# LayerNorm and shift of a feed-forward stage: the centring as one matmul, the affine part folded elsewhere, and the table loads and a copy placed on another engine's time

## The edit

The mean is no longer made and then subtracted: one matmul with the matrix I - 1/128 gives the centred values in PSUM, and ScalarE's square and VectorE's normalisation read them there. LN's scale is multiplied in the same operation as the inverse deviation. LN's shift goes through W1 into the first bias: six matmuls of one column with W1 as the weights, at the head of TensorE's program of the stage, and two small additions on VectorE. `shifted` is formed straight from PSUM and the old `y`, and `y` itself is updated behind it, in one operation over all columns, with the pad column masked in `shifted` separately. The variance moves to the unused columns of the banks of the centred values. The GELU table has an explicit load after the last Exp, and the table of Ln and Exp is loaded after the last GELU in place of the load at the head of the next attention. The upper half of `ys` is copied by ScalarE instead of VectorE.

```diff
@@ -74,7 +74,7 @@
 
 V_COLS = 32
 
-CONSTS = (("ident", P), ("ones_mean", P), ("ones_head", P), ("pair_sum", 2), ("causal", 2 * P), ("iota8", 8),
+CONSTS = (("ident", P), ("ones_mean", P), ("centre", P), ("ones_head", P), ("pair_sum", 2), ("causal", 2 * P), ("iota8", 8),
           ("base_tab", 4 * WIN))
 
 
@@ -1192,7 +1192,8 @@
                 rows = slice(0, 64) if t == 0 else slice(64, P) if t == UNITS else slice(0, P)
                 act.copy(r.attn[rows, t % UNITS, 0:nq], o_ps[rows, 0:nq]).then_inc(sem.out_copied, 1)
 
-            act.preload_act_table_set("natural_log_exp_and_others")
+            if l == 0:
+                act.preload_act_table_set("natural_log_exp_and_others")
             for t in STEPS:
                 if t >= 1:
                     copy_out(t - 1)
@@ -1343,22 +1344,29 @@
     first = WIN - lay.out
     HALVES = [slice(first + h * n, first + (h + 1) * n) for h in range(2)]
 
-    out_ps, mean_ps, var_ps = r.banks[0], (r.banks[7], r.banks[6]), (r.banks[0], r.banks[5])
-    gate_ps, value_ps, down_ps = r.banks[1:4], r.banks[4:7], (r.banks[7], r.banks[0])
+    out_ps, down_ps = r.banks[0], (r.banks[7], r.banks[0])
+    centred_ps = [bank[:, 0:n] for bank in (r.banks[7], r.banks[6])]
+    var_ps = [bank[:, BT // 2:BT // 2 + n] for bank in (r.banks[7], r.banks[6])]
+    gate_ps, value_ps = r.banks[1:4], r.banks[4:7]
+    bias_ps = r.banks[5][:, BT // 2:BT // 2 + 6]
 
     with nc.Block() as block:
 
         @block.tensor
         def _(pe):
             for h in range(2):
-                pe.wait_ge(sem.ffn_shifted, 4 * l + 2 * h + 2)
-                pe.matmul(mean_ps[h][:, 0:n], r.ones_mean[:, :], r.shifted[:, h, 0:n], start=True, stop=True, skip_group_check=True
-                          ).then_inc(sem.mean_made, 1)
-
-            pe.wait_ge(sem.residual_added, 3 * l + 3)
+                for m, (f, size) in enumerate(MID):
+                    i = 3 * h + m
+                    mm = pe.matmul(bias_ps[0:size, i:i + 1], r.w1[s][:, h * INNER2 + f:h * INNER2 + f + size], r.ln_gb[:, l, 1:2],
+                                   start=True, stop=True, skip_group_check=True)
+            mm.then_inc(sem.bias_turned, 1)
+            for h in range(2):
+                pe.wait_ge(sem.ffn_shifted, 5 * l + 3 + 2 * h)
+                pe.matmul(centred_ps[h], r.centre[:, :], r.shifted[:, h, 0:n], start=True, stop=True, skip_group_check=True
+                          ).then_inc(sem.centred, 1)
             for h in range(2):
                 pe.wait_ge(sem.centred_squared, 2 * l + h + 1)
-                pe.matmul(var_ps[h][:, 0:n], r.ones_mean[:, :], r.centred_sq[:, h, 0:n], start=True, stop=True, skip_group_check=True
+                pe.matmul(var_ps[h], r.ones_mean[:, :], r.centred_sq[:, h, 0:n], start=True, stop=True, skip_group_check=True
                           ).then_inc(sem.variance_made, 1)
             for h in range(2):
                 pe.wait_ge(sem.ffn_normed, 2 * l + h + 1)
@@ -1367,14 +1375,13 @@
                         if h:
 
                             pe.wait_ge(sem.gated if gate else sem.gate_applied, 6 * l + m + 1)
-                        elif m == 1 and not gate:
-
-                            pe.wait_ge(sem.logged, 2 * l + 2)
+                        elif m == 2 and not gate:
+
+                            pe.wait_ge(sem.ffn_normed, 2 * l + 2)
                         pe.matmul(banks[m][0:size, 0:n], r.w1[s][:, gate * INNER2 + f:gate * INNER2 + f + size],
                                   r.normed[:, h, 0:n], start=True, stop=True, skip_group_check=True).then_inc(made, 1)
 
-            pe.wait_ge(sem.centred, 2 * l + 2)
-            pe.wait_ge(sem.logged, 2 * l + 2)
+            pe.wait_ge(sem.residual_added, l + 1)
             for h in range(2):
                 for m, (f, size) in enumerate(MID):
                     pe.wait_ge(sem.gate_applied, 6 * l + 3 * h + m + 1)
@@ -1386,33 +1393,39 @@
         def _(dve):
 
             dve.wait_ge(sem.projected_out, l + 1)
-            for h, cols in enumerate((slice(first - 1, HALVES[0].stop), HALVES[1])):
-                at = slice(cols.start - lay.start, cols.stop - lay.start)
-                to = y[:, 1 + cols.start:1 + cols.stop]
-                dve.tensor_tensor(to, out_ps[:, at], to, ALU.add).then_inc(sem.residual_added, 1)
-                dve.wait_ge(sem.residual_added, 3 * l + 1 if h == 0 else 3 * l + 3)
+            for h, cols in enumerate(HALVES):
+                for rows, back in ((slice(0, 64), 0), (slice(64, P), 1)):
+                    at = slice(cols.start - back - lay.start, cols.stop - back - lay.start)
+                    dve.tensor_tensor(r.shifted[rows, h, 0:n], out_ps[rows, at], y[rows, 1 + cols.start - back:1 + cols.stop - back], ALU.add
+                                      ).then_inc(sem.ffn_shifted, 1)
                 if h == 0:
-                    hide_pad(dve, r, sem.residual_added)
-                    dve.wait_ge(sem.residual_added, 3 * l + 2)
-                cols = HALVES[h]
-                dve.tensor_copy(r.shifted[0:64, h, 0:n], y[0:64, 1 + cols.start:1 + cols.stop]).then_inc(sem.ffn_shifted, 1)
-                dve.tensor_copy(r.shifted[64:128, h, 0:n], y[64:128, cols]).then_inc(sem.ffn_shifted, 1)
-            for h in range(2):
-                dve.wait_ge(sem.ffn_shifted, 4 * l + 2 * h + 2)
-                dve.wait_ge(sem.mean_made, 2 * l + h + 1)
-                dve.tensor_tensor(r.centred[:, h, 0:n], r.shifted[:, h, 0:n], mean_ps[h][:, 0:n], ALU.subtract).then_inc(sem.centred, 1)
+
+                    dve.wait_ge(sem.ffn_shifted, 5 * l + 2)
+                    pad = max(0, WIN - OWN - 1 - first)
+                    own = WIN - OWN + 1 - first
+                    hidden = r.shifted[:, 0, pad:own]
+                    dve.tensor_tensor(hidden, hidden, r.keep[:, 3 - (own - pad):3], ALU.mult).then_inc(sem.ffn_shifted, 1)
+
+            dve.wait_ge(sem.ffn_shifted, 5 * l + 5)
+            to = y[:, first:1 + WIN]
+            dve.tensor_tensor(to, out_ps[:, first - 1 - lay.start:WIN - lay.start], to, ALU.add).then_inc(sem.residual_added, 1)
+            dve.wait_ge(sem.bias_turned, l + 1)
+            for rows, part in ((P, slice(0, 2)), (MID[2][1], slice(2, 3))):
+                dve.tensor_tensor(r.bias1[0:rows, :].rearrange("p (h m) -> p h m", h=2)[:, :, part],
+                                  bias_ps[0:rows, :].rearrange("p (h m) -> p h m", h=2)[:, :, part],
+                                  r.b1[0:rows, l, :].rearrange("p (h m) -> p h m", h=2)[:, :, part], ALU.add).then_inc(sem.bias_summed, 1)
             for h in range(2):
                 dve.wait_ge(sem.inverse_std, 2 * l + h + 1)
-                dve.tensor_tensor(r.scaled[:, h, 0:n], r.centred[:, h, 0:n], r.inv_std[:, h, 0:n], ALU.mult).then_inc(sem.scaled, 1)
-                dve.wait_ge(sem.scaled, 2 * l + h + 1)
-                dve.tensor_scalar(r.normed[:, h, 0:n], r.scaled[:, h, 0:n], r.ln_gb[:, l, 0:1], r.ln_gb[:, l, 1:2], ALU.mult, ALU.add
-                                  ).then_inc(sem.ffn_normed, 1)
+                dve.scalar_tensor_tensor(r.normed[:, h, 0:n], centred_ps[h], r.ln_gb[:, l, 0:1], r.inv_std[:, h, 0:n], ALU.mult, ALU.mult
+                                         ).then_inc(sem.ffn_normed, 1)
+            dve.wait_ge(sem.bias_summed, 2 * l + 2)
             for h in range(2):
                 for m, (f, size) in enumerate(MID):
                     dve.wait_ge(sem.gated, 6 * l + 3 * h + m + 1)
                     dve.wait_ge(sem.value_made, 6 * l + 3 * h + m + 1)
-                    dve.scalar_tensor_tensor(r.inner[0:size, h, m, 0:n], value_ps[m][0:size, 0:n], r.b1[0:size, l, m:m + 1],
+                    dve.scalar_tensor_tensor(r.inner[0:size, h, m, 0:n], value_ps[m][0:size, 0:n], r.bias1[0:size, m:m + 1],
                                              r.gate[0:size, h, m, 0:n], ALU.add, ALU.mult).then_inc(sem.gate_applied, 1)
+            dve.wait_ge(sem.residual_added, l + 1)
             for h, cols in enumerate(HALVES):
                 to = y[:, 1 + cols.start:1 + cols.stop]
                 dve.wait_ge(sem.ffn_made, 2 * l + h + 1)
@@ -1422,23 +1435,30 @@
                     if h == 0:
                         hide_pad(dve, r, sem.ffn_added)
                         dve.wait_ge(sem.ffn_added, 3 * l + 2)
-                    shift_tokens(dve, r, sem, cols)
+                    dve.tensor_copy(r.ys[0:64, cols], y[0:64, 1 + cols.start:1 + cols.stop]).then_inc(sem.ys_shifted, 1)
 
         @block.scalar
         def _(act):
             for h in range(2):
                 act.wait_ge(sem.centred, 2 * l + h + 1)
-                act.activation(r.centred_sq[:, h, 0:n], r.centred[:, h, 0:n], ACT.Square).then_inc(sem.centred_squared, 1)
+                act.activation(r.centred_sq[:, h, 0:n], centred_ps[h], ACT.Square).then_inc(sem.centred_squared, 1)
             for h in range(2):
                 act.wait_ge(sem.variance_made, 2 * l + h + 1)
```

(29 more changed lines are left out.)

## The computation

```python
def shift_tokens(t):                 # channels 64..127 are taken from the token before
    a, s = jnp.split(t, 2, -1)
    s = jnp.pad(s, ((0, 0), (1, 0), (0, 0)))[:, :-1]
    return jnp.concatenate([a, s], -1)

def ffn_layer(x, g, bln, W1, b1, W2, b2):
    mu = x.mean(-1, keepdims=True)
    var = ((x - mu) ** 2).mean(-1, keepdims=True)
    xn = (x - mu) / jnp.sqrt(var + 1e-05) * g + bln
    hg = xn @ W1 + b1
    a, gate = jnp.split(hg, 2, -1)
    return a * jax.nn.gelu(gate, approximate=False) @ W2 + b2

for i in range(DEPTH):               # DEPTH = 6
    x = attn_layer(shift_tokens(x), ...) + x
    x = ffn_layer(shift_tokens(x), ln_g[i], ln_b[i], W1[i], b1[i], W2[i], b2[i]) + x
```

## Where the time went without the edit

| | before |
|---|---|
| median of 3 runs (lowest, highest) | 1087.39 us (1083.45, 1112.76) |
| the profiled execution, its own time | 1088.87 us |
| its span on the slowest core | 1087.1 us (the 8 cores: 1064.4 to 1087.1) |
| TensorE matmuls busy | 811.0 us (75%) |
| VectorE busy | 698.6 us (64%) |
| ScalarE busy | 535.6 us (49%) |
| GpSimd busy | 258.2 us (24%) |
| granted TensorE clock, core 1 | 0.829 of full speed |

### One profiled run, no edit

How to read it: one execution, slowest core, us unless ns; L and a number is a source line. 1 busy time by engine, 2 the same in 40 slices (tenths; PEclk the granted TensorE clock), 3 DMA queues, 4 the chain that set the end, 5 groups by cost and what they waited for, 6 DMA issues and landing times. The chain is left out here.

```text
span 1087.1 us, 17815 instructions; the slowest of 8 cores (1064.4 to 1087.1 us)
## 1 busy us (share of the span) xinstructions
PE 811.0 (75%) x6075; PEld 423.8 (39%) x6075; DVE 698.6 (64%) x1676; ACT 535.6 (49%) x1511; POOL 258.2 (24%) x294
## 2 busy tenths in 40 slices
PE   2500541696774899999978979998987887887886
PEld 1200530132410223223234554565555455555565
DVE  4599569778476778785057746654674664664674
ACT  2400220455400355556748836763773664674683
POOL 1900009300010000000016503530460351261240
PEclk9855676587655799999979997886888988988998
DMA  4000000400355000000034105200620620420220
GB/s 133 1 0 0 1 1 0 138 1 1 98 64 57 1 1 2 1 1 1 2 94 109 37 1 144 70 18 10 157 52 1 146 62 2 129 66 4 46 46 5
DMA packets 31581, 46.26 MB, mean 43 GB/s; under 512 B 6610, under 2 KB 26995, under 8 KB 30596
## 3 DMA queue, kind: packets, MB, share of 16 engines
q1 hardware_dynamic: 29460, 44.07, 17.1%
q10 hardware_dynamic: 1968, 1.05, 0.4%
q0 software_dynamic: 64, 0.01, 0.0%
HBM read 24.31 MB, written 2.10 MB: 24 GB/s over the span
## 5 line engine op out<-in xcount | busy, mean ns | idle before, releaser
L817 DVE TENSOR_REDUCE part_max<-psum 128x1 f32<-128x512 f32 (+3 forms) x256 | 147.2, 633 | 48.9 <-PE psum L714 41.8
L810 ACT ACTIVATE weights<-psum 128x936 f32<-128x936 f32 (+3 forms) x128 | 110.8, 884 | 130.2 <-PE psum L736 116.3
L1184 ACT ACTIVATE probs<-psum,neg_max,q_scale 128x86 f32<-128x86 f32 (+5 forms) x320 | 129.7, 422 | 45.6 <-DVE neg_max L1265 45.5
L714 PE MATMUL psum<-k_all,q_all 96*128 96x512 bf16 (+3 forms) x256 | 103.4, 427 | 35.9 <-DMA q_all<-query_parts 12.3
L1236 DVE TENSOR_TENSOR products<-psum,tabs 128x464 f32<-128x464 f32 (+5 forms) x192 | 89.5, 525 | 53.0 <-ACT sq_k L1154 43.1
L1025 PE MATMUL psum<-ys,w_qk 128*128 128x464 f32 (+5 forms) x192 | 82.1, 556 | 11.1 <-PEq L1349 8.6
L1321 POOL TENSOR_TENSOR probs<-probs,inv_sums 128x344 f32<-128x344 f32 (+5 forms) x96 | 63.7, 665 | 106.5 <-DVE inv_sums L1274 77.0
L1325 POOL MEMSET products<- 128x64 f32 x6 | 0.9, 152 | 366.3 <-POOLq L1806 249.4
L1037 PE MATMUL psum<-w_v,ys 128*86 128x512 f32 (+5 forms) x160 | 85.4, 661 | 0.0
L736 PE MATMUL psum<-q_all,k_all 99*128 99x468 bf16 (+3 forms) x256 | 82.4, 353 | 1.2 <-ACT weights L810 0.9
L714 PEld LDWEIGHTS psum<-k_all,q_all 96*128 96x128 bf16 x256 | 25.5, 101 | 129.9 <-DVE part_max L817 99.5
(11 more groups left out here) (238 smaller groups left out, 1609.7 us busy)
## 6 DMA issues: line engine op xcount, KB each, us to landing
w_qk<-in_w_qk SPq DMA_DIRECT2D x6, 1024.0 KB
swapped<-products SPq DMA_DIRECT2D x32, 116.0 KB, 2.3
swapped<-products SPq DMA_DIRECT2D x32, 108.0 KB, 2.3
swapped<-products SPq DMA_DIRECT2D x32, 98.0 KB, 2.3
w_v<-in_w_v SPq DMA_DIRECT2D x6, 512.0 KB
wo<-in_w_out SPq DMA_DIRECT2D x6, 512.0 KB
swapped<-products SPq DMA_DIRECT2D x32, 90.5 KB, 2.2
swapped<-products SPq DMA_DIRECT2D x32, 81.5 KB, 2.2
```

The source lines that it names most:

```text
L714: mm = pe.matmul(bank[:, 0:keys], r.q_all[0:MAX_ROW, h, qt * P:(qt + 1) * P], r.k_all[0:MAX_ROW, h, kb * BT:kb * BT + keys], start=True, s ...
L810: act.activation(r.weights[:, i % 4, :, q0:BT], r.pairs[i % 2][:, :, q0:BT], ACT.Exp).then_inc(sem.exp_done, 1)
L817: dve.tensor_reduce(r.part_max[:, a, qt, kb:kb + 1], max_bank(m, i)[1][:, 0:max_keys(qt, kb)], AX.X, ALU.max).then_inc(sem.part_max_done, 1)
L1184: e = act.activation(r.probs[:, n % 3, part, g * kc:(g + 1) * kc], s_ps[part][:, g * kc:(g + 1) * kc], ACT.Exp, bias=r.neg_max[:, n % 2, i ...
```

## Timing with the edit

The edit saved 1.5% of the run time.

| | before | after |
|---|---|---|
| median (lowest, highest) | 1090.21 us (1083.45, 1112.76), 4 runs | 1070.36 us (1066.98, 1072.82), 4 runs |
| the profiled execution, its own time | 1088.87 us | 1070.45 us |
| its spans, fastest to slowest core | 1064.4 to 1087.1 us | 1047.7 to 1068.7 us |
| ratio | | 0.9845, 95% interval 0.9805 to 0.9885 |

The account below looks back on a forecast made before the run. Single durations on the feed-forward stage's serial engine-to-engine chain were taken to count, not busy shares. Six times 0.6 us in front plus five times 0.4 at the end gave 5.6 us, about 1080; predicted 1081.0 us, range 1074.0 to 1089.0.

Parts of the forecast that it names:

- The bias matmuls: Head of TensorE's feed-forward stage: six one-column matmuls take 1.2 to 1.8 us, eating 0 to 0.6 us of the saving.
- strongest way to be slower: Six one-column matmuls over 3 us, centring held 1.5 us net per stage, attention a few us slower: about 1096 us.
- The front: Feed-forward stage start to first square: 2.7 us becomes 1.9, 0.8 less, about 0.5 left after the six one-column matmuls.
- The normalisation: Single normalising operation on VectorE saves 0.4 us, mostly hidden behind the GELU table load; 0.1 us counted.
- The end of the stage: ScalarE takes over two copies of 0.27 us, the last beside VectorE's: about 0.4 us saved, five times.
- The moved table load: Head of the attention: gives nothing, since the first square there waited for TensorE, not the table.

## Looking back

### Why the prediction was wrong

**Outright.** The kernel became 17 us faster (1070.4 us against a forecast of 1081.0, range 1074.0 to 1089.0), and 12.5 us of that lie in the six feed-forward stages, which took 84.9 us a core before and 72.4 after. They became shorter because the LayerNorm's chain of hand-overs, which nothing else overlaps, and the end of the stage got 1.0 to 1.8 us shorter in each stage, 7.5 us together where the clock fell in both kernels and 9 by the terms below, and because the granted clock of TensorE, which had been at its lower level for part of 42 of the 48 stages of the eight cores, was so in 31 of them in one profiled execution and 26 in another; that is worth another 3 to 5 us. The forecast had the direction and the places right, gave 5.6 us for the durations, and had no term at all for the clock. (Its 5.6 us off the median of 1087.39 us are 1081.8; the "about 1080" beside its sum is not that difference.)

**The step that failed most: the clock.** The forecast took its durations from the first stage on one core, which happened to run without the lower level, and multiplied them by six. That first stage was 14.1 us long at a granted clock of 0.95, the second 16.1 us at 0.68, though it has fewer columns. On most cores the clock went to the lower of its two levels, 1.2 GHz instead of 2.4, mostly between 2 and 5 us after the stage's start, when TensorE had done only short matmuls of the mean and the variance and waited for VectorE and ScalarE between them, and it stayed there for 3 to 10 us, through W1's matmuls, on which GELU then waits. A first stage that falls is longer by 2.2 to 2.4 us (before: 13.99 us without the lower level and 16.35 with it; after: 12.22 and 14.42). Of 48 stages 6 escaped before, and 17 and 22 in two profiled executions after; 11 to 16 more stages at 2.3 us each, over 8 cores, are 3.2 to 4.6 us a core. Another estimate comes out near it: over all stages of both kernels, a microsecond more at the lower level goes with 0.34 us more of stage, and the change has 14.5 us less of it, which is 5.0 us and leaves 7.5 for the durations. The gain is smaller in stages that fall in both kernels (6.8 us at the lower level: 1.0 to 1.5 us shorter) than where neither falls (1.77 and 1.55 us in the first two).

**What the clock goes along with.** It isn't the matmuls that the change added where TensorE was idle. Put alone into the kernel before, they left the time as it was (ratio 1.0004, interval 0.9968 to 1.0041), and the whole change without them, and so without LN's shift, was at 0.9811 of before, with 24 of 48 stages free of the lower level. From kernel to kernel it goes along with the time until W1's matmuls start. In the first stage that was 5.60 us before, 5.07 with the centring matmul alone, 4.80 with the change but the mean subtracted again, and 4.28 with the change; the stages free of the lower level were 6, 10, 9 and 17 (22 the second time, and 23 with only the end of the stage put back). The difference stands in the second and third stages: of their 16 on eight cores, 1 was free before, 6 with the centring matmul alone, 6 with the mean subtracted again, and 11, 12 and 14 with the change's front. With the mean subtracted again, 3.0 us of added durations made the stages 5.7 us longer, and the kernel's ratio went from 0.9845 to 0.9911. That is the best evidence that a shorter chain keeps the clock up; each count comes from one execution. It is not the time to W1 alone, though: in the fourth to sixth stages of the change W1's matmuls start 3.7 to 3.9 us after the start where the clock is still up, sooner than the 4.16 us of the second, and yet 23 of those 24 stages had the lower level in them (0 to 3 of the 24 escaped in any kernel). They have fewer columns, so TensorE's short matmuls are shorter too; what decides there is not shown. The Trainium skill, "TensorE: Matmul & The Clock Gate", section "Part 1: The HAM clock gate (the "warmup" mystery)", says of the clock that "the default state is throttled, and activity releases the throttle". Its two levels, 1.2 and 2.4 GHz, are the granted 0.5 and 1.0 of the traces here; that 1.33 us more of matmuls at the head of the stage left the time as it was shows that not just any activity does it.

**The bias matmuls.** They were forecast to take 1.2 to 1.8 us, and to hold the centring by 0 to 0.6 us a stage. They took 1.33 us, and taking them out brought the first square forward by only 0.13 us in the first stage and 0.31 us in the last, 1.3 us over all six, so 0.2 us a stage. The forecast took off 0.3, a little too much. They never came near the 3 us of the forecast's strongest way to be slower.

**The front.** Forecast: 0.8 us less until the first square of the centred values, 0.5 after the bias matmuls, so 3.0 us over six stages. Measured: 2.69 to 1.83 us in the first stage, 0.86 less with the bias matmuls in it, and 4.1 us over six stages. At least about three quarters of that are the centring matmul: with the mean subtracted again the squares came 3.0 us later over six stages, and with the centring matmul alone in the kernel before they came 3.9 us sooner.

**The normalisation.** Forecast: 0.1 us a stage from doing it in one operation, since GELU starts only when its table is loaded. That reading was right for the first GELU, in both kernels 1.31 us after the last Exp. But W1's matmuls start earlier relative to it, more of them are done when the table is there, and the next GELUs run without waiting: from the first to the fourth GELU 1.67 us became 1.30 on cores at the full clock. The forecast followed one consumer of the earlier operand and not the ones behind it. The Trainium skill, "ScalarE: Activation LUTs", section "What ACT_TABLE_LOAD costs", puts a switch at about 2.66 us with a drain; here the load took 1.28 us and GELU started 1.29 us after the load's start, and the measurement decides.

**The end of the stage.** Forecast: 0.4 us in each of five stages, 2.0 us, for the copies that ScalarE takes over. Measured: 13.82 to 10.88 us from the first addition into `y` to the next attention, 2.9 us in all. With both copies back on VectorE and the table load back at the head of the attention they were 13.75 us again, so this term is shown by itself.

**The moved table load.** Forecast: nothing, because in the one attention that was read the first square waited 0.65 us for TensorE. That one ran at a granted clock of 0.81 and then 0.5, and with the most columns. In the others the load of 1.28 us was the last to end. With the load put back into the changed kernel the square started 1.30 us after the start of each attention, and without it 0.05 to 0.29 us sooner, 0.86 us over five.

**What stays open.** The mean span of a core fell by 16.9 us in the profiled executions, 12.5 of it in the feed-forward stages. The attention stages took 437.1 us before and 431.9 and 426.4 in two executions of the change, but 436.4 with the change less its bias matmuls, 436.1 with its end of the stage undone and 436.0 with the mean subtracted again, so most or all of their 5 us may be an accident of the execution. They follow the clock as well: a fit to the 48 attention durations of each of the eight profiled executions, with one level for each of the six attentions and a common slope for each of the two reduced clocks, gives 0.42 us for each us at 0.5 and 0.07 for each us at 0.81. Two cores of before also spent most of the second attention, 86.7 us long on core 1, at about 0.8 of the clock, where core 2 took 80.1 us at 0.98; that alone is about 1.5 us of the mean of 437.1. Whether the change has a part in the attention's clock is not shown.

### What to carry to other kernels

Before multiplying one stage's durations by the number of stages, read the granted clock of each stage: in a serial stretch where TensorE waits for the other engines, half a microsecond taken off ahead of the matmuls went along with fewer of them at 1.2 GHz instead of 2.4, and here that was worth a quarter to two fifths of the gain of these stages. Filling the idle time with small matmuls did not do the same. Follow an earlier operand to all its consumers, and read each wait in more than one stage, as the one that ends last changes with the width and the clock.

### What the runs showed that had not been expected

- The granted clock fell inside a stage that has no idle stretch of TensorE longer than about 1.6 us in its front (before, second stage on core 1: 1.57 us idle ahead of the first mean matmul, then 0.28 and 0.80), where TensorE was busy 12.33 of 16.10 us. It fell after low use in short pieces, without one long pause.
- Twelve passes of one column with 128 x 128 f32 weights took 1.33 us, 0.11 us each, nearly all of it weight loads (1.27 us). Beside VectorE's work on the first half they were nearly free.
- VectorE's addition from PSUM on 64 rows, 213 columns, took 0.79 us for two where the copy in SBUF took 0.27 each; so forming `shifted` straight from PSUM brought the first matmul forward only from 1.29 to 1.19 us after the stage's start (second stage: 1.25 to 1.19, and 1.00 without the bias matmuls ahead of it).
